# Spreading a layer norm over the stages of the group before it, in an attention and experts kernel

**Profile.** One profiled execution on the slowest core, in us unless ns is written; L12 is line 12 of the kernel. 1 busy time (PEld: TensorE's weight loads), 2 busy tenths in 40 slices (PEclk: granted clock), 3 DMA queues, 4 the chain that ended last, 5 costly groups with the idle time before them and its releaser, 6 DMA issues.

```text
span 4967.7 us, 52016 instructions; the slowest of 8 cores (4944.0 to 4967.8 us)
## 1 busy us (share of the span) xinstructions
PE 3923.2 (79%) x18984; PEld 1874.2 (38%) x19328; DVE 1448.3 (29%) x2228; ACT 547.0 (11%) x786; POOL 781.9 (16%) x633
## 2 busy tenths in 40 slices
PE   3333467568655529999999999999899999999992
PEld 1222233334322214444444444444344444444441
DVE  3344354454223340022112212221402112211225
ACT  1100111211222221100000000000120000000000
POOL 1222244234100001111111111101111111111100
PEclk8666678678777759999999999999999999999996
DMA  5444422122244456866676667666966686668663
GB/s 119 106 106 97 105 74 106 56 85 89 102 152 169 169 153 77 84 70 77 71 82 75 79 68 79 76 101 78 176 68 77 77 84 69 77 76 86 68 93 128
DMA packets 725796, 470.07 MB, mean 95 GB/s; under 512 B 593200, under 2 KB 701744, under 8 KB 704048
## 3 DMA queue, kind: packets, MB, share of 16 engines
q0 software_dynamic: 690512, 244.38, 44.4%
q1 hardware_dynamic: 25824, 155.23, 8.4%
q10 hardware_dynamic: 9216, 67.11, 3.9%
HBM read 643.94 MB, written 67.11 MB: 143 GB/s over the span
## 4 chain that ended last, share of the span: by engine, by line
PE 74%; DMA 9%; DVE 8%; issue 5%; ACT 2%; POOL 2%; DVEq 0%; ACTq 0%; SPq 0%; POOLq 0%
PE ps L279 70%; DVE mv_s L362 2%; PE psT L401 2%; DMA wq_buf<-wqT 2%; DMA wo_buf<-scr_wo 1%; DVE M_s L674 1%; ACT xn_t L389 1%; DMA out<-x2b_t 1%; DVE st_s L609 1%; POOL kt_s L646 1%; DMA x_t<-x 1%; POOL M_s L659 1%; PE ps L619 1%; DVE xn1T_s L407 1%; PE ps L625 1%
## 5 line engine op out<-in xcount | busy, mean ns | idle before, releaser
L279 PE MATMUL ps<-xn2T_h,w_buf 128*128 128x512 bf16 x9030 | 1991.0, 380 | 66.4 <-DMA w_buf<-w1T 40.3
L279 PEld LDWEIGHTS ps<-xn2T_h,w_buf 128*128 128x128 bf16 x9216 | 903.4, 98 | 1151.2 <-issue 70.2
L279 PE MATMUL ps<-w_buf,h_s 128*128 128x512 bf16 x4517 | 992.5, 379 | 14.9 <-DVE h_s L869 10.1
L869 DVE TENSOR_TENSOR h_s<-silu_t,ps 128x512 bf16<-128x512 f32 x288 | 197.9, 687 | 1900.1 <-PE ps L279 1855.6
L279 PEld LDWEIGHTS ps<-w_buf,h_s 128*128 128x128 bf16 x4608 | 449.9, 98 | 556.2 <-issue 17.2
L911 DVE SCALAR_TENSOR_TENSOR y_s<-ps,dw_s,y_s 128x512 f32<-128x512 f32 x480 | 360.2, 750 | 479.8 <-PE ps L279 479.8
L401 PE MATMUL psT<-ident_s,xn_t 128*128 128x128 bf16 x768 | 97.1, 306 | 480.3 <-ACT xn_t L389 413.7
L270 POOL DMA_DIRECT2D w_buf<-w1T x142 | 162.5, 1144 | 1930.0 <-PE ps L279 1242.8
L865 ACT ACTIVATE silu_t<-ps 128x512 f32<-128x512 f32 x288 | 172.0, 597 | 1679.6 <-PE ps L279 1619.6
L279 PE MATMUL ps<-wo_buf,o_g 128*128 128x512 bf16 x1001 | 228.4, 389 | 73.7 <-DMA wo_buf<-scr_wo 72.6
L401 PEld LDWEIGHTS psT<-ident_s,xn_t 128*128 128x128 bf16 x768 | 74.2, 137 | 503.7 <-issue 503.7
(11 more groups left out here) (79 smaller groups left out, 1836.7 us busy)
## 6 DMA issues: line engine op xcount, KB each, us to landing
w_buf<-w1T POOLq DMA_DIRECT2D x142, 512.0 KB, 7.2
w_buf<-w3T POOLq DMA_DIRECT2D x142, 512.0 KB, 6.8
w_buf<-w2T POOLq DMA_DIRECT2D x70, 1024.0 KB, 9.2
x_t<-x ACTq DMA_DIRECT2D x32, 1024.0 KB, 6.9
wq_buf<-scr_wq SPq DMA_DIRECT2D x32, 1024.0 KB, 4.8
wo_buf<-scr_wo SPq DMA_DIRECT2D x16, 2048.0 KB, 8.2
x_t<-xpre ACTq DMA_DIRECT2D x16, 1024.0 KB, 6.3
scr_x<-x_t SPq DMA_DIRECT2D x16, 1024.0 KB, 3.8
```

Source lines behind the costliest of these rows:

```text
L279: inst = t_.matmul(_ap, l, r_, start=(i == 0), stop=(i == n - 1))
L869: v.tensor_tensor(h_s[:, _i * THF + _t0: _i * THF + _t0 + _l], silu_t[:, 0:_l], ps[_pp + 1][:, 0:_l], ALU.mult),
```

**Starting point.**

| what | value |
|---|---|
| time, median of 2 runs | 5022.82 us (4962.80 to 5082.84) |
| profiled execution, its own time | 4969.35 us |
| its span, slowest core | 4967.7 us |
| PE busy over the span | 3923.2 us (79%) |
| PE busy from 700 to 900 us (a main group and part of two) | 122.20 us of 200.00 |
| PE busy from 300 to 500 us (pre groups) | 83.16 us of 200.00 |
| DVE busy from 700 to 900 us | 97.11 us of 200.00 |

**Reference program.**

```python
x = x + _layernorm(_L0_attn_ref(_layernorm(x), wq, wk, wv, wo))
x = x + _layernorm(_L0_ffn_ref(_layernorm(x), gate_w, gate_b, W1, W2, W3, Ws1, Ws2, Ws3))
# x: (4, 4096, 2048) f32
# _L0_attn_ref: q, k, v projections (16 heads, 4 kv heads of 128), rope on q and k,
#   linear attention with a decaying state carried from chunk to chunk, output projection
# _L0_ffn_ref: 8 experts of inner size 1024, the best 2 per token, and a shared expert
# _layernorm(x) = (x - mean) / sqrt(var + 1e-5)
```

**Modification.** The norm of the next group is cut into five early steps, emitted after k, after v, after the transposes of k, and, in a main group, after the third and sixth eighth of q (in a pre group, at once after the third step). The transposes and their copies stay where `lnphase` was, as `late`. The normed tiles get four buffers in place of two. The order of the loads moves too: tile 2 is now loaded behind the stats of tile 1 and the apply of tile 0 (before: behind the stats of tile 0), tile 3 behind the stats of tile 2 and the apply of tile 1.

```diff
--- before.py
+++ after.py
@@ -431,7 +431,7 @@
             cos_s = ea(nc.sbuf_tensor("cos_s", [128, GRP], F32))
             sin_s = ea(nc.sbuf_tensor("sin_s", [128, GRP], F32))
             x_t = [ea(nc.sbuf_tensor(f"x_t{i}", [128, D], F32)) for i in range(3)]
-            xn1_t = [ea(nc.sbuf_tensor(f"xn1_t{i}", [128, D], BF16)) for i in range(2)]
+            xn1_t = [ea(nc.sbuf_tensor(f"xn1_t{i}", [128, D], BF16)) for i in range(4)]
             xn1T_s = ea(nc.sbuf_tensor("xn1T_s", [128, 16 * GRP], BF16))
             wq_buf = [ea(nc.sbuf_tensor(f"wq_buf{i}", [128, 16 * 256], BF16)) for i in range(2)]
             q_fm = ea(nc.sbuf_tensor("q_fm", [128, H * GRP], BF16))
@@ -452,7 +452,7 @@
             b_wq = [Buf("wq0"), Buf("wq1")]
             b_cos, b_sin = Buf("cos"), Buf("sin")
             b_xt = [Buf(f"xt{i}") for i in range(3)]
-            b_xn1 = [Buf("xn1a"), Buf("xn1b")]
+            b_xn1 = [Buf(f"xn1_{i}") for i in range(4)]
             b_xn1T = Buf("xn1T")
             b_q, b_k, b_v, b_o = Buf("q"), Buf("k"), Buf("v"), Buf("o")
             b_st, b_qt, b_kt = Buf("st"), Buf("qt"), Buf("kt")
@@ -497,7 +497,7 @@
                             "p (r i) -> p r i", r=TPG),
                         _qdv, ALU.mult), [b_dst, b_qdec], [b_qt])
 
-            def lnphase(ga2):
+            def ln_steps(ga2):
                 is_pre2 = ga2 < cfg.n_pre
                 g2 = ga2 if is_pre2 else ga2 - cfg.n_pre
                 src_x2 = xpre_in if is_pre2 else x_in
@@ -506,21 +506,30 @@
                     row0 = g2 * GRP + tt * 128
                     act_dma(d_x0 if tt % 2 == 0 else d_x1, xts[:],
                             src_x2.ap()[row0:row0 + 128, :], writes=[bx])
-                def a1_tail(tt):
+                def a1_apply(tt):
                     xts, bx = x_t[tt % 3], b_xt[tt % 3]
-                    ln_apply(xn1_t[tt % 2][:], xts[:], bx, b_xn1[tt % 2], tt % 4)
-                    transpose_tile(xn1_t[tt % 2][:], b_xn1[tt % 2], xn1T_s,
-                                   b_xn1T, tt, TPG)
-                a1_load(0)
-                a1_load(1)
-                for tt in range(TPG):
-                    xts, bx = x_t[tt % 3], b_xt[tt % 3]
-                    ln_stats_staged([(xts[:], bx, tt % 4)])
-                    if tt >= 1:
-                        a1_tail(tt - 1)
-                    if tt + 2 < TPG:
-                        a1_load(tt + 2)
-                a1_tail(TPG - 1)
+                    ln_apply(xn1_t[tt % 4][:], xts[:], bx, b_xn1[tt % 4],
+                             tt % 4)
+                def st(tt):
+                    ln_stats_staged([(x_t[tt % 3][:], b_xt[tt % 3], tt % 4)])
+                early = [
+                    lambda: (a1_load(0), a1_load(1), st(0)),
+                    lambda: (st(1), a1_apply(0), a1_load(2)),
+                    lambda: (st(2), a1_apply(1), a1_load(3)),
+                    lambda: (st(3), a1_apply(2)),
+                    lambda: (a1_apply(3),),
+                ]
+                def late():
+                    for tt in range(TPG):
+                        transpose_tile(xn1_t[tt % 4][:], b_xn1[tt % 4],
+                                       xn1T_s, b_xn1T, tt, TPG)
+                return early, late
+
+            def lnphase(ga2):
+                early, late = ln_steps(ga2)
+                for f in early:
+                    f()
+                late()
 
             pend_st = []
             for ga in range(cfg.n_pre + cfg.n_main):
@@ -540,6 +549,11 @@
                 if ga == 0:
                     lnphase(0)
 
+                if ga + 1 < cfg.n_pre + cfg.n_main:
+                    ln_early, ln_late = ln_steps(ga + 1)
+                else:
+                    ln_early, ln_late = [lambda: None] * 5, lambda: None
+
                 for kv in range(HKV):
                     si = kv % 2
                     bk_ = kv % 2
@@ -547,6 +561,7 @@
                               xn1T_s[:, k * GRP:(k + 1) * GRP]) for k in range(16)]
                     mm_group(ps[bk_][:, 0:GRP], bps[bk_], pairs, [b_wk, b_xn1T])
                     rope_dve(si, ps[bk_][:, 0:GRP], bps[bk_], k_fm, b_k, kv * GRP)
+                ln_early[0]()
                 for tt in range(TPG):
                     bk_ = 2 + tt % 2
                     pairs = [(xn1T_s[:, k * GRP + tt * 128: k * GRP + (tt + 1) * 128],
@@ -555,6 +570,7 @@
                     vec(lambda v, _tt=tt, _b=bk_: v.tensor_copy(
                         v_s[:, _tt * 512:(_tt + 1) * 512], ps[_b][:, :]),
                         [bps[bk_]], [b_v])
+                ln_early[1]()
                 for cpair in range(TPG // 2):
                     def goT2(t_, _cp=cpair):
                         inst = None
@@ -571,6 +587,10 @@
                     act(lambda s_, _cp=cpair: s_.activation(
                         k_tok_s[:, _cp * 1024:(_cp + 1) * 1024], psT[:, :],
                         AF.Copy), [bpsT], [b_ktok])
+                ln_early[2]()
+                if is_pre:
+                    ln_early[3]()
+                    ln_early[4]()
                 if not is_pre:
                     for eighth in range(8):
                         wqb, bwq = wq_buf[eighth % 2], b_wq[eighth % 2]
@@ -585,9 +605,12 @@
                             mm_group(ps[bk_][:, 0:GRP], bps[bk_], pairs, [bwq, b_xn1T])
                             rope_dve(si, ps[bk_][:, 0:GRP], bps[bk_], q_fm, b_q,
                                      m * GRP, qdec_h=m)
-
-                if ga + 1 < cfg.n_pre + cfg.n_main:
-                    lnphase(ga + 1)
+                        if eighth == 2:
+                            ln_early[3]()
+                        elif eighth == 5:
+                            ln_early[4]()
+
+                ln_late()
 
                 for c in range(TPG):
                     if not is_pre:
```

**Effect.** The changed kernel takes 4911.11 us (median of all 9 runs) against 4969.27 us for the kernel before (all 8 runs). By the ratio 56 us are gone, by the two medians 58.

A forecast was written before the change was run, and what follows sets the result against it. No attention-stage engine was taken as full; the chain of waits through the norm decides. From 4969 us, main groups gain 30 and pre groups lose 6, giving 4945 us, range 4915 to 5005.

The forecast's parts named there:

- The step that failed: the pre groups: Four pre groups: nothing long follows the k transposes to hide the norm, so each loses 1.5 us, 6 in all.
- the series of loads: Pre groups: loads 2 and 3 come one behind the other, each with 6.3 to 10 us transfer and 6 us statistics and apply.
- the first load wait: Pre groups, norm behind the projections: this wait was forecast to go; no separate size given.
- the transposes' copies: Pre groups: all copies of transposes were forecast to stand behind the last statistics; no separate size given.
- my lower bound: Pre group: low end of the 402 to 409 us counted for the end of the norm stretch, which was 404.
- My upper bound for a transfer: Pre groups, loads of tiles 2 and 3: 10 us, the top of the 6.3 to 10 us counted per transfer.
- The delay of v, 5 us: Pre groups: the last v copy comes 5 us later than before; the end was counted from there.
- 25 us gained behind q and 15 paid: Three main groups: only eight half transposes (17 us) remain behind q; delayed projections cost part; net gain 10 each, 30 in all.
- the copy of transposed k: Main groups: this copy waits on ScalarE for one tile's statistics and apply, about 6 us.
- the statistics of tile 2: Main groups: they hold up VectorE and so q's rope, for a late-issued load of 6.3 us; about 5 us of stall.
- the statistics of tile 0: Main groups: those of tiles 0 and 3 were forecast to cost about 2 us each.
- Within 2%: Whole kernel: chance 0.97 within 2%, against 0.02 for faster and 0.01 for slower by over 2%.

**Why the time fell, and why the prediction was wrong.**

**The main cause.** The norm of the next group stood alone on the chain of waits between the projections and the chunk loop. The change shortened that stretch in all seven groups that have it, by two different means; together these are the 34 and 41 us of the table. In the three main groups, statistics and applies now run beside the 57 us of q matmuls, and 42.2 us between q and the scores became 15.5 (first main group); with the norm spread in the main groups alone these groups were 16, 10 and 16 us shorter. In the four pre groups it was the early issue of the first two loads of x: with nothing but these loads moved, the pre groups took 106.9, 120.2, 119.1 and 119.3 us, with the whole change 102.7, 121.3, 119.9 and 120.2, before 111.7, 130.4, 127.7 and 128.5. The early statistics and applies shorten the stretch behind v in the pre groups by another 5 us (37.6 to 38.0 in place of 42.4 to 42.8, medians of the cores), but they delay v by as much; only in the first pre group, where v was not delayed, do these 4 to 5 us remain. Spread in one kind of group alone, the kernel took 4935.81 us (main) and 4936.80 us (pre), against 4966.91 before.

**The step that failed: the pre groups.** I forecast 4945 us, 24 less than the profiled 4969; it became 4911.11. I had charged each pre group a loss of 1.5 us, 6 in all; they gained 8 to 9 us each, 34 in all. This term alone is 40 us off; the main groups gained 11 more than forecast, and the later start (8), the longer last group (3) and the output projection (5), none of them in my sum, took away 16. Within the term the parts were named rightly, but the series of loads was sized too long, and so the balance came out with the wrong sign: the first load wait (10.4 us) did go, loads 2 and 3 did come one behind the other, and the transposes' copies did wait for the last statistics. But I counted 6.3 to 10 us of transfer and 6 us of work for each step of that series, 25 to 32 us for two. The trace of the changed kernel has 4.77 and 4.93 us of waiting, and from one load's issue to the next 8.9 us (343.40 to 352.30), 18 for two. The work between is only the statistics and the Ln: the 2.1 us apply, which stands ahead of the load in ScalarE's program, does not hold it back, as the timeline of ScalarE and its queue shows (a load that begins 0.02 us after the apply):

```profile
343.38 2.09 ACT L389 ACTIVATE xn_t<-x_t,mv_s 128x2048 bf16<-128x2048 f32 x1
343.40 0.33 ACTq L264 DMA_DIRECT2D x_t<-xpre  x1
```

So the stretch behind v was 37 us and not the 45 to 52 that I counted; about 7 of the 8 us down to my lower bound are this series, and the first of the eight half transposes was done while a load was under way. My upper bound for a transfer had been taken from the first wait before the change (10.4 us), where two loads are issued together; loads 2 and 3 travel alone. With the loads of tiles 2 and 3 put back to their old places in the changed kernel, the pre groups fell by another 4 to 5 us each (and the kernel took 4878.33 us, about half of the difference being elsewhere): the serial loads are a cost, but the group gets back only 4 to 5 us without them.

**The delay of v, 5 us: borne out.** I had said that the last v copy comes 5 us later than before. From the first k matmul to the second half of v the third pre group takes 39.6 us in the changed kernel (289.4 to 329.0) and 34.3 us with only the loads moved (288.9 to 323.2). The statistics of tile 0, ahead of the v copies on VectorE, cost 5.3 us. Against the kernel before only 2.6 us show in the group I looked at (37.0), since its weight transfers, which hold GpSimd and through it the rope of k, took 11.3 and 12.1 us there against 10.0 and 10.3 in the changed kernel; by the medians of the cores v ends 5.1, 5.7 and 4.8 us later after the first k matmul in the second to fourth pre group.

**The main groups: the sum right, a little low, its parts partly by luck.** I forecast 25 us gained behind q and 15 paid, net 10. In the first main group 26.7 were gained and 10.3 paid: TensorE waits 7.54 us in place of 2.60 for the copy of transposed k (I had said 6 more), q stalls for 2.4 us (I had said 5 for the statistics of tile 2). In the second and third, 26.8 were gained and 15.4 and 14.4 paid, but not in the shares that I gave: v ended 5.6 and 4.7 us later (I had said 2, for the statistics of tile 0), from there to q it took 5 us more (I had said 6), and q took 4.5 longer (I had said 7, for tiles 2 and 3). The errors nearly cancel. The net was 15, 12 and 13 us in the medians of the cores, 41 in sum where I had 30.

**Not foreseen: a later start and a longer end.** The first k matmul comes at 62.5 us in place of 54.9. It waits for its weights, and these land later, because the first two loads of the second group's x (issued at 45.12 us) now run beside their transfer (37.58 to 63.59 us). DMA issues of the first 90 us on core 7, before and after (KB each, median us to landing):

```profile
x_t<-xpre ACTq DMA_DIRECT2D x4, 1024.0 KB, 6.5
wkT_s<-wkT POOLq DMA_DIRECT2D x1, 2048.0 KB, 18.6
```

```profile
x_t<-xpre ACTq DMA_DIRECT2D x6, 1024.0 KB, 9.8
wkT_s<-wkT POOLq DMA_DIRECT2D x1, 2048.0 KB, 26.0
```

On the eight cores the weight transfer took 17.3 to 19.2 us before and 24.4 to 26.2 after. In every kernel in which these loads came early the first k matmul started at 59.6 to 62.5 us, and in those without at 54.3 to 55.9, also in the one whose first norm had the new order. The weights are issued by GpSimd and x by ScalarE, and they still slow one another. The Trainium skill says so in "DMA: Bandwidth & Descriptors", section "Issuing engines are not separate DMA queues": transfers started by different engines run on the same 16 DMA engines and interleave. By that rule the 26.0 us in place of 18.6 are no surprise, and the trace agrees.

The last main group took 172.6 us in place of 169.5 although the change puts nothing into it. TensorE's granted clock differs there: averaged over the group, between the levels 1.2 and 2.4 GHz, it was 0.84 of the full clock before and 0.81 after (medians of the cores). The q matmuls took 55.4 us in both; k with v (34.7 to 37.0) and the chunk loop (71.6 to 73.7) got longer. The kernel with the spread in the main groups alone also had 0.81, and 171.7 us; the other four kernels had 0.84, and 168.9 to 169.3. What lowered the clock was not tested.

**The chances and the range.** "Within 2%" was right. The range began at 4915 us because the pre groups were booked as a loss, and 4911.11 lies just under it.

**What to carry to other kernels.**

Before pricing work that a change hides, ask in which stage there is something long to hide it behind: here the statistics paid off only beside the 57 us of q matmuls, while in the short groups two early loads gave all of the gain but 1 to 2 us. A series of dependent transfers is priced from the spacing of issues of the same kind in the trace, and not from the longest wait of a load that was issued late; an item ahead of a DMA issue in program order counted here only where the issue waits for it. Early loads have a price where they meet the transfers that start the kernel, and a serial wait read from the chain is an upper bound: taking two waits of 4.8 and 4.9 us out gave 4 to 5 us, since other work was close behind, and a small step of VectorE then met a product on GpSimd and took 3 us longer.

**Seen on the hardware and not expected.**

- A DMA issue from ScalarE's program began 0.02 us after a 2.09 us apply ahead of it had begun (343.40 against 343.38). With the loads put back, the load of tile 3, which goes into the buffer that the apply ahead of it reads, began only 0.08 us after that apply's end (333.91 against 333.83).
- An operation of VectorE on 128x1 numbers took 3.24 us in place of 0.16 when it met a 3.60 us product of two SBUF tensors on GpSimd, and ended 0.01 to 0.02 us after it, in every pre group of two of the kernels on all eight cores (2.2 to 3.2 us there).
- Two loads of 1 MB beside a weight transfer of 2 MB to SBUF lengthened the latter from 18.6 to 26.0 us and moved the start of the kernel's projections by 5 to 8 us.
